# A second load of x in blocks of 32 channels, turned on the vector engine, with new instruction orders

### What does this kernel compute?

```
q, k, v = x @ Wq.T, x @ Wk.T, x @ Wv.T         # split in 16 heads
q, k = elu(q) + 1, elu(k) + 1
y[t] = sum_{s<=t} (q[t].k[s]) v[s] / (sum_{s<=t} q[t].k[s] + 1e-6)
x = layernorm(x + y @ Wp.T + bp)
x_prev = x shifted by one token (zeros first)
r = sigmoid((mu_r*x + (1-mu_r)*x_prev) @ W_r.T)
k = square(relu((mu_k*x + (1-mu_k)*x_prev) @ W_k.T))
out = layernorm(x + r * (k @ W_v.T))
```

### Which lines change?

x is loaded twice. The tiles of before (`x_sb`) now serve only the residual. A second copy, `x_blocks`, holds on each group of 32 partitions one block of 32 channels, with 16 groups of 32 tokens along the free dimension; it comes in four transfers per row, whose contiguous pieces are 32 floats (128 bytes). One VectorE transpose per row turns each 32 by 32 piece in place, which gives `xT` directly. The four transposes on TensorE and the copy on ScalarE are gone. The PSUM bank that they held is given away and all banks are laid out anew (values of one row keep banks 0 and 1, scores 4 to 7). Every engine's list is new: a loop for the middle rows, in another order than before, and orders written out for the first and last rows. The functions that the lists call do what the same stages did before.

In the diff, cut to its core, the lists of the first and last rows are left out but for a few lines.

```diff
+    x_blocks = sb("x_blocks", [E, 2, NCH, C])
...
-    pXT, pF, pKT = banks[:, 0, :], tiles(banks[:, 0, :]), tiles(banks[:, 0, :])
-    pZ = banks[:, 1:3, :]
-    pA = banks[:, 1:5, :]
-    pAV = banks[:, 3:5, 0:2 * NB * GV].rearrange("p k (b g n) -> p k b g n", g=2, b=NB)
-    pV, pX1T, pK = tiles(banks[:, 5, :]), banks[:, 5, :], banks[:, 5, :]
-    pKV = banks[:, 6:8, 0:2 * NB * GV].rearrange("p k (t b n) -> p k t b n", t=2, b=NB)
-    pYT, pR = banks[:, 6, :].rearrange("p (b n) -> p b n", b=NB), tiles(banks[:, 6, :])
-    pWP = tiles(banks[:, 7, :])
-    pW1, pW2 = banks[:, 3, :], banks[:, 4, :]
+    pZ = banks[:, 6:8, :]
+    pV, pKT = tiles(banks[:, 3, :]), tiles(banks[:, 3, :])
+    pKV = banks[:, 4:6, 0:2 * NB * GV].rearrange("p k (t b n) -> p k t b n", t=2, b=NB)
+    pA = banks[:, 4:8, :]
+    pAV = banks[:, 0:2, 0:2 * NB * GV].rearrange("p k (b g n) -> p k b g n", g=2, b=NB)
+    pYT, pWP = banks[:, 1, :].rearrange("p (b n) -> p b n", b=NB), tiles(banks[:, 2, :])
+    pX1T, pK = banks[:, 3, :], banks[:, 2, :]
+    pR, pF = tiles(banks[:, 0, :]), tiles(banks[:, 2, :])
+    pW1, pW2 = banks[:, 5, :], banks[:, 2, :]
...
+        def load_x_blocks(n):
+            wait(sp, xT_ready, n - 1)
+            for c in range(NB):
+                sp.dma_start(x_blocks[C * c:C * c + C, n % 2, :, :],
+                             x[n, :, C * c:C * c + C].rearrange("(g p) f -> p g f", p=C)).then_inc(x_blocks_in[n % 2], DMA)
...
+        load_weights(0, 3, qkv_loaded)
+        load_x_blocks(0)
+        load_x_blocks(1)
...
+        load_x_blocks(2)
+        spread_values(0)
+        spread_queries(0)
+        spread_values(1)
+        load_x_blocks(3)
+        load_x(0)
+        spread_states(0)
+        spread_queries(1)
...
+        for i in range(8, 16):
+            load_x_blocks(i)
+            spread_states(i - 3)
+            spread_queries(i - 2)
+            load_x(i)
+            spread_values(i - 1)
+            store(i - 8)
...
+        for i in range(5, 13):
+            add_bias(i)
+            second_residual(i - 4)
+            prefix_states(i)
+            square(i - 3)
+            deviations_2(i - 4)
+            deviations_1(i - 1)
...
-                nc.scalar.activation(xT[:, n % 2, :], pXT, ACT.Copy).then_inc(xT_ready, 1)
...
+        for i in range(8, 15):
+            relu_k(i - 6)
+            copy_y(i - 4)
+            first_norm(i - 5)
+            tanh_r(i - 6)
+            copy_k(i - 2)
+            copy_x1(i - 5)
+            scale_r(i - 5)
+            second_norm(i - 7)
+            exp_z(i - 1)
+            relu_z(i - 1)
+            copy_v(i)
...
+        def turn_x(n):
+            dve.wait_ge(x_blocks_in[n % 2], NB * DMA * (n // 2 + 1))
+            wait(dve, z_ps, n - 1)
+            wait(dve, v_ps, n - 1)
+            nc.vector.transpose(xT[:, n % 2, :], x_blocks[:, n % 2, :, :].rearrange("p g f -> p (g f)")).then_inc(xT_ready, 1)
...
+        clear_blocks()
+        turn_x(0)
+        turn_x(1)
+        complement_mu()
+        phi(0)
+        turn_x(2)
+        head_columns()
+        clear_heads(0)
...
+        for i in range(8, 16):
+            phi(i - 2)
+            moments_2(i - 7)
+            mask_scores(i - 3, 2)
+            mask_scores(i - 3, 3)
+            mask_scores(i - 3, 0)
+            mask_scores(i - 3, 1)
+            first_residual(i - 4)
+            moments_1(i - 4)
+            gate(i - 6)
+            mix_k(i - 5)
+            turn_x(i)
+            mix_r(i - 5)
+            clear_heads(i - 2)
+            denominators(i - 3)
+            divide(i - 3)
...
-            if live(n):
-                if n == 0:
-                    pe.wait_ge(pool_setup, IDENT_DONE)
-                pe.wait_ge(x_in[n % 2], DMA * (n // 2 + 1))
-                if n < 6:
-                    wait(pe, k_tok_ready, n - 1)
-                wait(pe, rk_ready, n - 5)
-                for t in range(TT):
-                    last = nc.tensor.transpose(pXT[:, E * t:E * t + E], x_sb[:, n % 2, t, :], ident[:, :])
-                last.then_inc(xT_ps, 1)
...
+        def project_v(n):
+            pe.wait_ge(xT_ready, n + 1)
+            for t in range(TT):
+                last = mm(pV[:, t, :], xT[:, n % 2, E * t:E * t + E], wT[:, WV, :], start=True, stop=True)
+            last.then_inc(v_ps, 1)
+        def project_qk(n):
+            pe.wait_ge(xT_ready, n + 1)
+            for w in (WQ, WK):
+                last = mm(pZ[:, w, :], wT[:, w, :], xT[:, n % 2, :], start=True, stop=True)
+            last.then_inc(z_ps, 1)
...
+        for i in range(7, 15):
+            within_chunks(i - 3, 0, True)
+            project_qk(i - 1)
+            within_chunks(i - 3, 1)
+            keys_by_values(i - 2)
+            across_chunks(i - 3)
+            pe.wait_ge(mu_r_ready, i - 4)
+            pe.wait_ge(x1T_ready, i - 4)
+            project_v(i)
+            pe.wait_ge(rk_ready, i - 5)
+            ffn_k(i - 5)
+            pe.wait_ge(kv_ready, i - 1)
+            pe.wait_ge(z_read, 2 * i)
+            scores(i - 2, (0, 1))
+            turn_y(i - 3)
+            scores(i - 2, (2, 3)).then_inc(A_ps, 1)
+            pe.wait_ge(v_ready, i + 1)
+            turn_k(i - 1)
+            ffn_r(i - 5)
+            pe.wait_ge(relu_ready, i - 4)
+            project_y(i - 3)
+            pe.wait_ge(th_ready, i - 4)
+            within_chunks(i - 2, 3, True)
+            within_chunks(i - 2, 2)
+            pe.wait_ge(k_tok_ready, i)
+            turn_x1(i - 4)
+            pe.wait_ge(z1_ready, i - 2)
+            ffn_v(i - 5)
...
+        turn_y(15)
+        ffn_r(13)
+        pe.wait_ge(relu_ready, 14)
+        project_y(15)
+        pe.wait_ge(mu_r_ready, 14)
+        pe.wait_ge(x1T_ready, 14)
+        turn_x1(14)
+        pe.wait_ge(z1_ready, 16)
+        ffn_v(13)
+        pe.wait_ge(rk_ready, 14)
+        ffn_k(14)
+        pe.wait_ge(th_ready, 14)
+        ffn_r(14)
+        pe.wait_ge(mu_r_ready, 15)
+        pe.wait_ge(x1T_ready, 15)
+        turn_x1(15)
+        pe.wait_ge(relu_ready, 15)
+        ffn_v(14)
+        pe.wait_ge(rk_ready, 15)
+        ffn_k(15)
+        pe.wait_ge(th_ready, 15)
+        ffn_r(15)
+        pe.wait_ge(relu_ready, 16)
+        ffn_v(15)
```

More of the change, by code:

```diff
@@ L26, in postln_block_kernel @@
     DMA = 16
-    assert E == 128 and H * D == E and T == TT * E and G * J == H
+    assert B == 16 and E == 128 and H * D == E and T == TT * E and G * J == H
     with ExitStack() as ctx:
@@ new lines, in spread_values, with spread_states @@
+            def spread_values(n):
+                sp.wait_ge(v_ready, n + 1)
+                wait(sp, av_ps, n - 1)
+                wait(sp, v_in, NB * DMA * n)
+                for b in range(NB):
+                    rows = slice(C * b, C * b + C)
+                    sp.dma_start(v_blocks[rows, n % 2, :, 1 + b, :], v_blocks[rows, n % 2, :, 0, :]).then_inc(v_in, DMA)
+            def spread_states(n):
+                if n == 0:
+                    sp.wait_ge(states_cleared, 1)
+                sp.wait_ge(state_ready, ADDS * (n + 1))
+                wait(sp, av_ps, n - 1)
+                wait(sp, state_in, G * DMA * n)
+                for g in range(G):
+                    rows = slice(C * g, C * g + C)
+                    sp.dma_start(state_bd[rows, n % 2, g % 2, :, :].rearrange("p c n -> p (c n)"),
+                                 state[rows, :, :, :].rearrange("p t b n -> p (t b n)")[:, GV:NCH * GV]).then_inc(state_in, DMA)
@@ new lines, in spread_queries, with store @@
+            def spread_queries(n):
+                if n == 0:
+                    sp.wait_ge(q_cleared, 1)
+                sp.wait_ge(phi_ready, n + 1)
+                wait(sp, A_ps, n - 1)
+                wait(sp, q_in, J * DMA * n)
+                for j in range(J):
+                    sp.dma_start(q_by_j[j::J, n % 2, j, :], phiT[j::J, n % 2, 0, :]).then_inc(q_in, DMA)
+            def store(n):
+                sp.wait_ge(o_ready, n + 1)
+                wait(sp, out_done, DMA * n)
+                sp.dma_start(out[n, :, :].rearrange("(t p) f -> p t f", p=E), o_sb[:, n % 2, :, :]).then_inc(out_done, DMA)
@@ L162, in _, with load_weights @@
+            def load_weights(first, last, loaded):
+                weights = (Wq, Wk, Wv, Wp, W_r, W_k, W_v)
+                for k in range(first, last):
+                    sp.dma_start(w_in[:, k, :], weights[k][:, :]).then_inc(loaded, DMA)
+            load_weights(0, 3, qkv_loaded)
+            load_x_blocks(0)
+            load_x_blocks(1)
+            load_weights(3, 7, w_loaded)
             sp.dma_start(bias_row[:, :], bp.rearrange("(a f) -> a f", a=1).broadcast_to([E, E])).then_inc(w_loaded, DMA)
@@ L205, in _ @@
+            spread_states(13)
+            store(8)
+            spread_queries(14)
+            spread_values(15)
+            store(9)
+            spread_states(14)
+            spread_queries(15)
+            spread_states(15)
+            store(10)
+            store(11)
+            store(12)
```

(438 more changed lines are left out.)

693 lines of the change are left out of this document (309 added, 384 removed).

### What did one profiled run look like?

How to read it: one execution, slowest core, us unless ns; L and a number is a source line. 1 busy time by engine, 2 the same in 40 slices (tenths; PEclk the granted TensorE clock), 3 DMA queues, 4 the chain that set the end, 5 groups by cost and what they waited for, 6 DMA issues and landing times.

```text
span 267.8 us, 14860 instructions
## 1 busy us (share of the span) xinstructions
PE 236.6 (88%) x6439; PEld 175.5 (66%) x6439; DVE 179.2 (67%) x472; ACT 166.0 (62%) x309; POOL 175.3 (65%) x286
## 2 busy tenths in 40 slices
PE   3778798999999999999999999999999999966530
PEld 2456476767786767777777778586777777745320
DVE  6534465776677758686867777686868689887440
ACT  3452233848467684849585875868584848387842
POOL 7105254656486758777676867676878767868682
PEclk9999999999999999999999999999999999999985
DMA  4332424242323242423434242524242323230112
GB/s 114 87 102 48 133 66 117 74 102 84 88 76 94 57 122 62 134 61 94 107 89 121 81 133 63 143 53 137 57 141 60 105 47 87 64 101 2 39 40 78
DMA packets 33760, 23.20 MB, mean 87 GB/s; under 512 B 4000, under 2 KB 29600, under 8 KB 33696
## 3 DMA queue, kind: packets, MB, share of 16 engines
q1 hardware_dynamic: 33696, 22.27, 30.8%
HBM read 4.72 MB, written 4.19 MB: 33 GB/s over the span
## 4 chain that ended last, share of the span: by engine, by line
PE 69%; POOL 11%; DMA 5%; SPq 4%; issue 4%; DVE 3%; ACT 2%; POOLq 0%; ACTq 0%; DVEq 0%
PE banks L495 10%; PE banks L646 9%; PE banks L504 7%; PE banks L600 6%; PE banks L530 6%; PE banks L542 5%; PE banks L589 4%; PE banks L516 4%; PE banks L609 4%; PE banks L548 4%; SPq L185 3%; PE banks L578 3%; POOL rstd L235 3%; PE banks L564 3%; PE banks L624 3%
## 5 line engine op out<-in xcount | busy, mean ns | idle before, releaser
L268 POOL TENSOR_TENSOR state<-kv,state 128x36 f32<-128x36 f32 x48 | 26.9, 561 | 48.1 <-DVE kv L440 45.6
L387 DVE TENSOR_TENSOR A_sb<-banks,causal 128x512 f32<-128x512 f32 x64 | 39.8, 684 | 19.1 <-PE banks L495 19.1
L495 PE MATMUL banks<-q_by_j,phiT 32*32 32x128 f32 x2048 | 35.0, 279 | 4.3 <-DMA q_by_j<-phiT 2.9
L495 PEld LDWEIGHTS banks<-q_by_j,phiT 32*32 32x32 f32 x2048 | 23.5, 103 | 20.8 <-issue 18.2
L235 POOL TENSOR_TENSOR rstd<-var_eps,minus_half 128x4 f32<-128x4 f32 x32 | 34.7, 1086 | 2.7
L504 PEld LDWEIGHTS banks<-v_blocks,A_sb 128*32 128x32 f32 x2048 | 22.6, 109 | 17.4 <-issue 15.0
L290 ACT ACTIVATE x<-z,shift,rstd 128x128 f32<-128x128 f32 x64 | 26.3, 482 | 11.2 <-POOL z L279 10.0
L394 DVE BATCH_NORM_STATS2 stats<-z 128x6 f32<-128x128 f32 x128 | 27.8, 280 | 5.6 <-POOL z L279 5.0
L646 PE MATMUL banks<-xT,wT 128*128 128x512 f32 x64 | 31.4, 614 | 0.0
L418 DVE SCALAR_TENSOR_TENSOR mixed<-x1T,one_minus_mu,mu_x 128x512 f32<-128x512 f32 x16 | 12.8, 801 | 25.5 <-ACT mu_x L368 25.5
L504 PE MATMUL banks<-v_blocks,A_sb 128*32 128x36 f32 x2048 | 28.8, 200 | 1.2 <-issue 0.9
(11 more groups left out here) (65 smaller groups left out, 468.2 us busy)
## 6 DMA issues: line engine op xcount, KB each, us to landing
v_blocks<-v_blocks SPq DMA_DIRECT2D x64, 72.0 KB
state_bd<-state SPq DMA_DIRECT2D x64, 67.5 KB
x_sb<-in_L_attn_x SPq DMA_DIRECT2D x16, 256.0 KB, 3.1
q_by_j<-phiT SPq DMA_DIRECT2D x64, 64.0 KB, 2.3
out<-o_sb SPq DMA_DIRECT2D x16, 256.0 KB, 3.1
w_in<-in_L_attn_Wq SPq DMA_DIRECT2D x1, 64.0 KB, 2.6
w_in<-in_L_attn_Wk SPq DMA_DIRECT2D x1, 64.0 KB, 2.4
w_in<-in_L_attn_Wv SPq DMA_DIRECT2D x1, 64.0 KB, 2.5
```

The source lines that it names most:

```text
L268: nc.gpsimd.tensor_tensor(state[:, t, 0, :], kv[:, t - 1, 0, :], state[:, t - 1, 0, :], ALU.add).then_inc(state_ready, 1)
L387: nc.vector.tensor_tensor(A_sb[:, n % 2, g, :, :, :].rearrange("p t j q -> p (t j) q"), pA[:, g, :].rearrange("p (a q) -> p a q", q=C), ca ...
L495: last = mm(pA[C * b:C * b + C, g, J * C * t:J * C * t + J * C], phiT[rows, n % 2, 1, tok:tok + C], q_by_j[rows, n % 2, :, tok:tok + C], s ...
```

### How fast was the old version?

| | us |
|---|---|
| median of 3 runs | 272.86 (271.47 to 275.63) |
| the profiled execution's own time | 270.03 |
| its span, first to last instruction | 267.8 |
| TensorE matmuls (PE) busy | 236.6 (88%) |
| VectorE (DVE) busy | 179.2 (67%) |
| GpSimd (POOL) busy | 175.3 (65%) |
| ScalarE (ACT) busy | 166.0 (62%) |

### What happened to the run time?

The kernel now needs 2.4% more time.

The changed kernel takes 278.56 us (median of 4 runs, 275.7 to 279.23), the kernel before 272.17 us beside it. The ratio is 1.0235, with a 95% interval of 1.013 to 1.034. The profiled execution has a span of 277.5 us, 9.7 us more than before; it is the slowest of the four, so this pair lies further apart than the medians, which differ by 6.4 us.

What follows compares the result with a forecast made beforehand. The prediction took TensorE to set the time in the steady part; 272.9 less 10 us for its removed transposes and 5 us for fill and drain gave 258 us, with a range of 248 to 269 us.

Steps and rivals of the forecast that it cites:

- the transfers were priced by packets: Queue 1: 2,048 more packets a row at 39 ns each, 5 us of the queue per row, share about two thirds.
- as long as no other list becomes the slowest: Steady rows: condition for TensorE's saving to count; VectorE rises from about 11.4 to 12.1 us in 15, still below TensorE.
- The slow case: States and queries queue behind new packets, TensorE waits 1.5 us or more per row, end near 282 us; slower over 2%: 0.07.
- TensorE's rows: Steady part: removing 64 transposes of x takes 10.9 us, 0.68 us a row, from TensorE and shortens every row.
- the 0.6 to 0.8 taken for it: Each row: time in us assumed for the added VectorE transpose of 128x512, from an addition of 662 ns.
- 10 of 10.9 us off the end: Whole kernel: about 10 of the 10.9 us of transposes removed from TensorE should come off the end.
- 5 us from fill and drain: Both ends: turning x early lets projections fill holes, 5 us saved, an estimate with little under it.

### Why was the prediction wrong?

The forecast was 258 us, within 248 to 269, from 272.9; measured were 278.56 us against 272.17, a ratio of 1.0235.

**Main cause.** The four extra transfers per row fill SyncE's instruction list. An issue took SyncE 0.6 to 0.9 us on the mean, by kind, and the new ones hardly less with a sixteenth of their packets (0.57 against 0.61 us). In a steady row the issues took 9.42 of 14.23 us before and 13.16 of 13.68 us after, end to end, so the copies of states and queries went out late, and TensorE's waits for those two grew from 3.5 to 13.1 us. Without the loads from row 2 on the changed kernel took 266.54 us, 0.989 of the kernel before. With all four issues but a sixteenth of the packets it took 276.57 us, 1.026. So these 10 us hang on the issues, not on packets or bytes. In the profiled executions they were lost in two places: in the first six rows (6.0 us with the full loads, 2.5 with the small ones), where urgent copies stood behind loads, and in six middle rows (3.7 and 4.1 us), which the full list kept from getting shorter.

**The step that failed: the transfers were priced by packets.** The prediction gave the new transfers 39 ns per packet, 5 us of the queue per row, and asked only whether copies queue behind them. It never counted the time that SyncE needs to issue them, though the trace before had it: about 0.6 us an issue, 14 issues a row. It called TensorE the bound "as long as no other list becomes the slowest" and then looked at VectorE alone. The slow case that it named, near 282 us with states and queries late by 1.5 us or more in each row, had the right wait, which measured 13.1 us or 0.8 us a row. It had the wrong cause, packets ahead in the queue: a copy of queries still landed 2.4 us after its issue (median, 2.3 before). The packet price was also too high: queue 1's busy share rose from 30.8% of 267.8 us to 39.2% of 277.5 us for 33,792 more packets, which is 12 ns each. The Trainium skill, page "DMA: Bandwidth & Descriptors", section "Rules for kernel authors", says that spreading transfers over the issuing engines doesn't help bandwidth and "only saves sequencer issue time". In this kernel that time was what was scarce. With the loads issued by ScalarE the kernel took 273.81 us, with 2.46 us of ScalarE per row: the time moved with the issues.

**What was right: TensorE's rows.** The step that taking 0.68 us per row from TensorE shortens the steady rows holds once SyncE is free. Without the loads, six middle rows took 82.1 us against 86.6, 0.75 us a row; with the old orders and the turn on VectorE they took 84.4, 0.37 us a row. The VectorE transpose took 705 ns, within the 0.6 to 0.8 taken for it.

**What was too large: 10 of 10.9 us off the end.** The gain counts only where TensorE sets the time. Without the loads the nine rows from 6 to 15 gave 6.7 us (118.6 against 125.3), and the first six gave none (84.4 against 83.5).

**What was wrong in sign: 5 us from fill and drain.** With the new orders and no loads, row 0 came 3.2 us later to its matmuls across chunks (31.4 against 28.2 us) and the drain took 1.0 us more. Part of the loss in the fill goes with the clock. TensorE was busy for 7.42 us of the 10 up to 24.7 us, and the granted clock was then 0.50 until 28.1 us; it was busy for 1.08 of the next 3.40 us, and the clock was 0.51 until 34.9 us. The kernel before had 1.00 there. Of the ten executions of the kernel without loads, the three with a mean clock of 0.985 or more took 264.2 to 265.1 us, the others, at 0.962 to 0.976, 266.1 to 270.4. Old and new orders end alike without the loads, 267.38 and 266.54 us. So even without the full list the forecast of 258 would have been missed, and the move of the turn off TensorE was worth 2 to 3 us, not 15.

**The share of the new orders.** The loads cost 10 us with the new orders (276.57 against 266.54 us, the first of them with small packets), 5.4 us with the old orders and the turn on VectorE (272.81 against 267.38), and 1.8 us, inside the interval, with the old orders and the turn on TensorE, where the list had 48.4 us of slack in one wait and 37.2 of it were used up. So the same four issues cost more in the kernels whose rows would otherwise be shorter. In the fill of the changed kernel, states that were ready at 64.78 us were issued at 70.95 us, behind values, x and the blocks of a row that was four rows away. That this order of the list is what makes the new orders more sensitive is read from the trace and not shown: a list with those loads moved behind the states was not tried, and the new PSUM layout was not told apart from the new orders.

### What carries over to other kernels?

A DMA issue is an instruction in somebody's list: count the issues per row and multiply by their duration from the trace, and compare the sum with the period that you hope for, as for any engine. The busy table does not show this list, the chain of waits and SyncE's timeline do; what it costs only a run with the issues taken out tells, since a kernel whose chain had SyncE at 19% was hardly slower. Work that is moved off the bounding engine is paid only down to the next full list. In an in-order list of transfers, try the urgent copies ahead of loads for rows far ahead; here the trace suggests it, and no run tried it.

### What did the runs show of the hardware that was not expected?

- Pieces of 128 bytes were cheap here: 12 ns of an engine's time for each packet added, against 39 ns as the mean of the packets before, and four loads of 512 such pieces took SyncE hardly longer to issue than four with 32 pieces (39.2 and 36.2 us for 64 issues, of which the first eight are alike).
- VectorE and GpSimd took longer over some instructions when they worked side by side; no run separated them, so that one slowed the other is read from the timelines. In the changed kernel the second `mixed` took 1,217 ns on the mean against 804 before, often beside GpSimd's additions, and GpSimd's second residual 1,562 against 1,329. In the run without loads three additions on GpSimd took 3.97 us while a VectorE memset of 1.86 us and the step after it ran; before, the same three took 1.87 us. The Trainium skill, page "Advanced Engine Details and Errata", section "GPSIMD Details", says that the two share a read and a write interface and conflict when VectorE has two SBUF inputs; the durations of `mixed`, which has two, agree.
